# Graph network of four layers: two edge loops with four buffers, and the gathered rows of layer 3 added by TensorE

### Which function is being tuned?

```python
def L0(h, ...):
    Wh = h @ W + b
    Wr, Wc = Wh[row], Wh[col]
    dot = sum(Wr * Wc, -1)
    sim = dot / maximum(norm(Wr) * norm(Wc), EPS)
    base = adj_v * softplus(deg_coeff[0] * deg_v + deg_coeff[1]) * (row != col)
    prop_pos = segment_sum((base * relu(sim))[:, None] * Wc, row)
    prop_neg = segment_sum((base * -relu(-sim))[:, None] * Wc, row)
    return scale * (coeff[0] * prop_pos + coeff[1] * prop_neg + coeff[2] * Wh)

def L3(x, ...):
    edge_input = concatenate([x[row], x[col], edge_attr, d_raw], -1)   # 64 + 64 + 16 + 1
    h = silu(edge_input @ ew1 + eb1)                                   # 128 wide
    m_ij = silu(h @ ew2 + eb2)
    agg = segment_sum(m_ij, row)
    return x + silu(concatenate([x, agg], -1) @ nw1 + nb1) @ nw2 + nb2

for layer in (L0, L1, L2, L3):
    x = x + layer(relu(layernorm(x)), ...)
```

### Which lines change?

In the loops of layers 0 and 3 the gathered rows, the source rows and the marks get four buffers each; the loops go round in fours, and a load starts when the turn four before it has let its buffer go. The marks are loaded once for both scans, in layer 3 in bfloat16. In layer 0 GpSimd waits for the weights of the turn four before instead of for copies of the gathered norms; these copies and those of the coupling go away, and VectorE reads the norms and the coupling in place. In layer 3 the gathered rows are no longer transposed into a bank of their own: a product with the identity adds them in the bank of the features' product, of which there are now two, and one of VectorE's two additions goes away. Indices are staged once for two turns. In other stages only the start values of a few semaphores change.

In layer 0:

```diff
-        q = two("q", [P, T, 2 * (D + 1)])
-        vr, wide, ob = two("vr", [P, T, 2, D]), two("wide", [P, T, 2, D]), two("ob", [P, UE])
-        fm, sm, a, a2, b, prod, seg = (two(n, [P, UE]) for n in ("fm", "sm", "a", "a2", "b", "prod", "seg"))
-        den, rcp, sim, pos, mix, wgt = (sb(n, [P, T * 2]) for n in ("den", "rcp", "sim", "pos", "mix", "wgt"))
+        def many(n, name, shape, dt=F32):
+            return [sb(f"{name}{s}", shape, dt) for s in range(n)]
...
         @block.sync
...
-                if used(g.q):
-                    sp.wait_ge(S["filled"], g.n + 1)
...
-
-            def marks(buf, g, sem):
-                sp.dma_start(buf[g.s][:, :], spread_marks(c.same, g.n)).then_inc(S[f"{sem}{g.s}"], 16)
...
-            def body(g):
-                rows_and_marks(g)
-                if used((g - 1).q):
-                    sp.wait_ge(S["seg_made"], g.n)
-                    waited(sp, S["sync_waited"])
-                marks(sm, g - 1, "sm_in")
...
+                if g.late(4):
+                    sp.wait_ge(S["seg_made"], g.n - 3)
+                half_marks(sp, marks[g.s], c.same, g, S[f"marks_in{g.s}"])
...
         @block.gpsimd
         def _(pool):
-            with pool.Fori(0, HU // 2) as i:
-                for s in range(2):
-                    g = 2 * i + s
-                    pool.wait_ge(S["staged"], g + 2)
-                    pool.wait_ge(S["t_up"], g + 1)
-                    pool.wait_ge(S["norms_kept"], g + 1)
-                    waited(pool, S["pool_waited"])
-                    for h in range(2):
-                        for k in range(T):
-                            nc.gpsimd.indirect_dma_start(
-                                q[s][:, k, h * (D + 1):(h + 1) * (D + 1)], None, c.normed_rows[h],
-                                bass.IndirectOffsetOnAxis(idx[s][:, k, h:h + 1], 0)).then_inc(S[f"gathered{s}"], 16)
+            def body(g):
+                pool.wait_ge(S["staged"], g.q2 + 1)
+                if g.late(4):
+                    pool.wait_ge(S["weights_made"], g.n - 3)
+                waited(pool, S["pool_waited"])
+                for h in range(2):
+                    for k in range(T):
+                        nc.gpsimd.indirect_dma_start(
+                            q[g.s][:, k, h * (D + 1):(h + 1) * (D + 1)], None, c.normed_rows[h],
+                            bass.IndirectOffsetOnAxis(idx[g.s // 2][:, h, g.s2 * T + k:g.s2 * T + k + 1], 0))\
+                            .then_inc(S[f"gathered{g.s}"], 16)
...
             def weigh(g):
-                st = Steps(dve, S["step"], 1 + PER * g.n)
-                dve.wait_ge(S["rooted"], g.n + 2)
-                dve.wait_ge(S["coupled"], g.n + 2)
-                dve.wait_ge(S["norms_kept"], g.n + 3)
-                st.run(v.tensor_tensor(den[:, :], rt[g.s][:, :], norm[g.s][:, :, :].rearrange("p k h -> p (k h)"), ALU.mult))
+                st = Steps(dve, S["step"], PER * g.n)
+                dve.wait_ge(S["rooted"], g.n + 1)
+                if g.late(1):
+                    dve.wait_ge(S["weights_made"], g.n)
+                if g.late(2):
+                    dve.wait_ge(S["weights_up"], g.n - 1)
+                st.run(v.tensor_tensor(den[:, :].rearrange("p (k h) -> p k h", h=2),
+                                       rt[g.s2][:, :].rearrange("p (k h) -> p k h", h=2),
+                                       q[g.s][:, :, 0:2 * (D + 1):2 * D + 1], ALU.mult))
                 st.run(v.tensor_scalar(den[:, :], den[:, :], COS_EPS, None, ALU.max))
                 st.run(v.reciprocal(rcp[:, :], den[:, :]))
-                st.run(v.tensor_tensor(sim[:, :], rcp[:, :], sums_ps[g.s][:, T * 2:T * 4], ALU.mult))
...
-                v.tensor_tensor(wide[g.s][:, :, :, :].rearrange("p k h d -> p (k h) d"), spread(mix[:, :], D),
-                                spread(cpl[g.s][:, :, :].rearrange("p k h -> p (k h)"), D), ALU.mult)\
+                v.tensor_tensor(wide[g.s2][:, :, :, :],
+                                spread(mix[:, :].rearrange("p (k h) -> p k h", h=2), D),
+                                spread(shared[:, :, bass.ds(g.n * T, T)].rearrange("p h k -> p k h"), D), ALU.mult)\
                     .then_inc(S["weights_made"], 1)
```

Of the new buffers there:

```diff
+        idx = many(2, "idx", [P, 2, 2 * T], I32)
+        q = many(4, "q", [P, T, 2 * (D + 1)])
+        vr = many(4, "vr", [P, T, 2 * D])
+        marks = many(4, "marks", [P, UE])
+        rt = many(2, "rt", [P, T * 2])
+        wide, ob = many(2, "wide", [P, T, 2, D]), many(2, "ob", [P, UE])
+        a, a2, b, prod, seg = (many(2, n, [P, UE]) for n in ("a", "a2", "b", "prod", "seg"))
+        den, rcp, sim, pos, mix = (sb(n, [P, T * 2]) for n in ("den", "rcp", "sim", "pos", "mix"))
```

In layer 3:

```diff
-        fm, sm, a, part, total, hid, msg, seg = (two(n, [P, UE]) for n in
-                                                 ("fm", "sm", "a", "part", "total", "hid", "msg", "seg"))
-        ft, pre, my, ot = (local.enter_context(nc.psum_tensor("l3_p" + n, [P, UE], F32)) for n in
-                           ("ft", "pre", "my", "ot"))
-        qt, vt = ([local.enter_context(nc.psum_tensor(f"l3_{n}{s}", [P, UE], F32)) for s in range(2)]
-                  for n in ("qt", "vt"))
+        def many(n, name, shape, dt=F32):
+            return [sb(f"{name}{s}", shape, dt) for s in range(n)]
+
...
+        pre, vt = ([local.enter_context(nc.psum_tensor(f"l3_{n}{s}", [P, UE], F32)) for s in range(2)]
+                  for n in ("pre", "vt"))
...
             def body(g):
-                rows_and_marks(g)
-                if used((g - 1).q):
-                    sp.wait_ge(S["seg_made"], g.n)
-                    waited(sp, S["sync_waited"])
-                marks(sm, g - 1, "sm_in")
-
-            zero = Turn(0, 0)
-            rows_and_marks(zero)
-            body(zero + 1)
-            body(zero + 2)
-            turns(sp, body, 3, LOOPS - 1, UNITS)
-            sp.wait_ge(S["seg_made"], UNITS)
-            marks(sm, Turn(UNITS // 2 - 1, 1), "sm_in")
+                if g.late(4):
+                    sp.wait_ge(S["t_up"], g.n - 3)
+                waited(sp, S["sync_waited"])
+                sp.dma_start(rec[g.s][:, :, :], unit_rows(c.records, g)).then_inc(S[f"feat_in{g.s}"], 16)
+                sp.dma_start(vr[g.s][:, :, :], unit_rows(c.src_wide, g)).then_inc(S[f"rows_in{g.s}"], 16)
+                if g.late(4):
+                    sp.wait_ge(S["seg_made"], g.n - 3)
+                waited(sp, S["sync_waited"])
+                sp.dma_start(marks[g.s][:, :], c.same16[bass.ds(g.n * UE, UE), :].rearrange("e o -> (e o)")
+                             .partition_broadcast(P)).then_inc(S[f"marks_in{g.s}"], 16)
...
         @block.gpsimd
         def _(pool):
-            with pool.Fori(0, UNITS // 2) as i:
-                for s in range(2):
-                    pool.wait_ge(S["staged"], 2 * i + s + 2)
-                    pool.wait_ge(S["t_up"], 2 * i + s + 1)
-                    waited(pool, S["pool_waited"])
-                    for k in range(T):
-                        nc.gpsimd.indirect_dma_start(
-                            q[s][:, k, :], None, c.node_wide,
-                            bass.IndirectOffsetOnAxis(idx[s][:, k:k + 1], 0)).then_inc(S[f"gathered{s}"], 16)
+            def body(g):
+                pool.wait_ge(S["staged"], g.q2 + 1)
+                if g.late(4):
+                    pool.wait_ge(S["pre_up"], g.n - 3)
+                waited(pool, S["pool_waited"])
+                for k in range(T):
+                    nc.gpsimd.indirect_dma_start(
+                        q[g.s][:, k, :], None, c.node_wide,
+                        bass.IndirectOffsetOnAxis(idx[g.s // 2][:, g.s2 * T + k:g.s2 * T + k + 1], 0))\
+                        .then_inc(S[f"gathered{g.s}"], 16)
+
+            for n in range(4):
+                body(quad(n))
+            quads(pool, body, 4, UNITS)
...
             def feature_turn(g):
-                pe.wait_ge(S[f"feat_in{g.s}"], 16 * (g.q + 1) + 1)
...
             def turn(g):
+                pe.wait_ge(S[f"rows_in{g.s}"], 16 * (g.q + 1))
+                if g.late(2):
+                    pe.wait_ge(S["summed"], g.n - 1)
+                for k in range(T):
+                    mm = t.transpose(by_tile(vt[g.s2][:, :])[:, k, :], vr[g.s][:, k, :], c.ident[:, :])
+                mm.then_inc(S["t_up"], 1)
+
+            def features(g):
+                pe.wait_ge(S["feat_kept"], g.n + 1)
+                if g.late(2):
+                    pe.wait_ge(S["summed"], g.n - 1)
+                t.matmul(pre[g.s2][:, :], w_attr, feat[g.s2][:, :], start=True, stop=True)
                 pe.wait_ge(S[f"gathered{g.s}"], 64 * (g.q + 1))
-                pe.wait_ge(S[f"rows_in{g.s}"], 16 * (g.q + 1) + 1)
-                if used(g.q):
-                    pe.wait_ge(S["part_made"], g.n)
-                for rows, up in ((q, qt), (vr, vt)):
-                    for k in range(T):
```

(145 more changed lines are left out.)

372 lines of the change are left out of this document (161 added, 211 removed).

### Where does the old version spend its time?

The page is one execution under the profiler, slowest core; times in us unless marked ns, Lnnn a source line. Parts: engine busy times, 40 slices in busy tenths (PEclk is TensorE's granted clock), DMA queues, the critical chain, the costliest instruction groups (busy, mean ns, idle before and its releaser), DMA issues. The chain is left out here.

```text
span 14553.1 us, 176766 instructions
## 1 busy us (share of the span) xinstructions
PE 7399.2 (51%) x36526; PEld 5937.6 (41%) x36526; DVE 6585.7 (45%) x18929; ACT 2587.6 (18%) x8234; POOL 9211.9 (63%) x8457
## 2 busy tenths in 40 slices
PE   3555555555555554255555533111113737787775
PEld 2444444444444443255555532111112424444443
DVE  5744444444444443144444442222224826666663
ACT  0011111111111111011111110000001514444442
POOL 0388888888888884566666651777774036666663
PEclk9999999999999999555555555555556958888896
DMA  1133333333333333333333321444445817777773
GB/s 55 26 58 58 58 58 58 57 58 58 58 58 58 58 57 42 93 103 103 104 103 104 102 74 59 102 101 103 101 103 144 289 57 231 232 228 226 229 231 106
DMA packets 1612739, 1529.15 MB, mean 105 GB/s; under 512 B 917387, under 2 KB 1034336, under 8 KB 1610282
## 3 DMA queue, kind: packets, MB, share of 16 engines
q1 hardware_dynamic: 1016058, 966.68, 22.1%
q0 software_dynamic: 451200, 297.17, 15.6%
q10 hardware_dynamic: 145440, 264.83, 4.9%
HBM read 1001.01 MB, written 526.79 MB: 105 GB/s over the span
## 5 line engine op out<-in xcount | busy, mean ns | idle before, releaser
L654 POOL DMA_INDIRECT agg_part<-sums,row x1616 | 2534.7, 1568 | 1077.9 <-ACT rec L501 585.8
L1025 POOL DMA_INDIRECT l_q<-normed_rows,l_idx x1616 | 1601.2, 991 | 1040.6 <-issue 679.0
L1967 POOL DMA_INDIRECT l_q<-node_wide,l_idx x1616 | 1625.7, 1006 | 810.1 <-issue 532.3
L546 PE MATMUL picks<-hist_now,pick 104*128 104x64 f32 x3232 | 1090.9, 441 | 1996.2 <-ACT hist_now L506 1977.4
L1509 POOL DMA_INDIRECT l_q<-node_rows,l_idx x1616 | 1525.8, 944 | 572.6 <-issue 533.4
L657 POOL DMA_INDIRECT records<-rec,place x1616 | 1575.9, 975 | 492.2 <-issue 492.2
L546 PEld LDWEIGHTS picks<-hist_now,pick 104*128 104x128 f32 x3232 | 829.0, 317 | 2182.8 <-ACT hist_now L506 2163.7
L1523 PE MATMUL l_qt<-ident,l_q 128*128 128x128 f32 x808 | 224.4, 433 | 1765.3 <-DMA l_q<-node_rows,l_idx 1765.3
L613 DVE CUSTOM_DVE_ANT_0 junk<-picks,shot_lo 128x64 f32<-128x64 f32 x1616 | 266.0, 221 | 1566.2 <-PE picks L546 1566.2
L1569 DVE TENSOR_TENSOR_SCAN l_a<-l_fm,l_a,l_vt 128x512 f32<-128x512 f32 x202 | 258.4, 1279 | 1504.0 <-PE l_vt L1523 1504.0
L1040 PE MATMUL l_qt<-ident,l_q 128*128 128x128 f32 x808 | 224.5, 433 | 1343.3 <-DMA l_vr<-src_rows 1094.2
(11 more groups left out here) (349 smaller groups left out, 18383.5 us busy)
## 6 DMA issues: line engine op xcount, KB each, us to landing
l_fm<-same_as_before SPq DMA_DIRECT2D x808, 256.0 KB
l_sm<-same_as_before SPq DMA_DIRECT2D x606, 256.0 KB
src_wide<-row_zeros SPq DMA_DIRECT2D x404, 256.0 KB
l_vr<-src_rows SPq DMA_DIRECT2D x404, 256.0 KB, 15.7
l_vr<-src_wide SPq DMA_DIRECT2D x404, 256.0 KB
seg_wide<-l_ob ACTq DMA_DIRECT2D x404, 256.0 KB
src_rows<-row_zeros SPq DMA_DIRECT2D x404, 128.0 KB
seg_rows<-l_ob ACTq DMA_DIRECT2D x202, 256.0 KB, 5.7
```

Source lines behind the costliest of these rows:

```text
L546: t.matmul(picks[:, k * LO:(k + 1) * LO], pick[s][:, k * P:(k + 1) * P], table[k % 2][:, :], start=True, stop=True).then_inc(S["picked"], 1)
L654: nc.gpsimd.indirect_dma_start(c.agg_parts[n], bass.IndirectOffsetOnAxis(row[s][:, k:k + 1], 0), sums[s][:, k, :], None, compute_op=ALU.ad ...
L1025: nc.gpsimd.indirect_dma_start(q[s][:, k, h * (D + 1):(h + 1) * (D + 1)], None, c.normed_rows[h], bass.IndirectOffsetOnAxis(idx[s][:, k, h ...
L1967: nc.gpsimd.indirect_dma_start(q[s][:, k, :], None, c.node_wide, bass.IndirectOffsetOnAxis(idx[s][:, k:k + 1], 0)).then_inc(S[f"gathered{s ...
```

### How fast was the old version?

| | before |
|---|---|
| time, median of 3 (lowest, highest) | 14576.63 us (14572.01, 14595.28) |
| profiled execution: its own time | 14554.86 us |
| profiled execution: span of the profile | 14553.1 us |
| busy TensorE, VectorE, ScalarE, GpSimd | 7399.2, 6585.7, 2587.6, 9211.9 us |
| busy shares of the same | 51%, 45%, 18%, 63% |
| gathers of layer 0, first to last start | 6030.3 to 8584.1 us |
| gathers of layer 2's first loop | 9075.0 to 11154.8 us |
| gathers of layer 3 | 11947.7 to 14323.6 us |

### What was expected?

The prediction took GpSimd's gathers to bound layer 0 (gain 370 us) and TensorE to bound layer 3 (gain 55); together 425 us off 14,577, forecast 14,155 us, range 13,990 to 14,340.

### What happened to the run time?

Run time went down by 4.6%.

The changed kernel took 13,914.23 us (median of 4 runs, 13,880.71 to 13,922.79) against 14,584.22 us before: a ratio of 0.9537, with a 95% interval of 0.9518 to 0.9555.

A forecast was written before the change was run, and what follows sets the result against it.

The forecast's parts named there:

- the size of layer 0's gain: Layer 0's first-to-last gathers: four buffers bring 2,570 us down to 2,200, a gain of 370 us.
- GpSimd as the limit there: Layer 0: GpSimd's gathers set the pace once buffered; TensorE (1,433 us) and VectorE (1,131 of 2,570) are far from full.
- The step that failed: Layer 3: TensorE becomes the limit at about 5.75 us a unit, 2,320 us, so the gain is only some 55 us.
- a gap of 0.33 to 0.42: Layer 0: gap added to the gather's own 0.99 us, giving 2,130 to 2,280 us for 1,616 gathers.
- TensorE's 4.65 us of before: Layer 3: TensorE busy 1,878 of 2,377 us, 4.65 us in each of 404 units, the base for its new load.
- the four transposes of gathered rows: Layer 3: transposes that the products replace, costing TensorE 0.73 us of a unit.
- eight passes of products: Layer 3: float32 products, two passes each, priced at 1.82 us by eight such weight loads elsewhere.
- GpSimd's floor: Layer 3: 1.34 us for each of 1,616 gathers, 2,160 us, below TensorE's 2,320.
- VectorE is off the path: Layer 3: VectorE's lost addition is off the limiting path; no gain was counted for it.
- The slow side: Layer 3: products and weight loads do not overlap, TensorE 7.5 us a unit, 3,040 us, whole 14,870; chance of slower 0.04.

### Why was the prediction wrong?

The forecast was 14,155 us, 425 less, with 13,990 as the lower bound; the kernel took 13,914, 670 less. The direction, the size of layer 0's gain and GpSimd as the limit there were right. The step that failed is that in layer 3 TensorE becomes the limit.

- **Main cause.** In the loops of layers 0 and 3 GpSimd no longer waits between its indirect gathers. It has 1,616 in each; one takes 0.94 us undisturbed and 0.30 us pass before the next. The gaps between them fell by 461 us in layer 0 and by 259 in layer 3, to 492 in both, and the gathers themselves grew by 44 and 54. So layer 0 went from 2,554 to 2,136 us and layer 3 from 2,376 to 2,171, 1.32 and 1.34 us a gather, which is the mean gather (1.018 and 1.039 us) and the gap. These two make 622 of the 674 us between the profiled executions.
- **Layer 0: right in size, and the buffers were only one of two sufficient reasons.** The prediction let four buffers take layer 0 down to the gather's own 0.99 us plus a gap of 0.33 to 0.42, 2,130 to 2,280 us, and took 2,200. It came out at 2,136, at the lower end, and that by luck: the gap was shorter than either bound, 0.305, and the gather longer, 1.018. Nor did it need the buffers. The change also loads the marks as two loads of 64 partitions instead of one whose outermost dimension is 2. With that alone in the kernel before, two buffers and all, layer 0 took 2,157 us: the source rows' load, queued behind the marks, landed after 3.8 us instead of 15.7, and TensorE's transposes, GpSimd's condition for the next gathers, came in time. The trace of before had it: of TensorE's idle time in 2 ms of layer 0, 882.9 us ended with the landing of the source rows, and SyncE took 5.1 us to issue one such load against 0.33 in layer 2. With the slow form back in the changed kernel, once a turn, layer 0 still took 2,151 us, so that the rest of the change, four buffers and single loads with it, would have done it too.
- **Layer 3: the step that failed.** For a unit of 512 edges the prediction took TensorE's 4.65 us of before, replaced the four transposes of gathered rows (0.73 us) by eight passes of products (1.82) and came to 5.75, above GpSimd's floor of 2,160/404 = 5.35. TensorE in fact takes 1,862/404 = 4.61 us, and GpSimd with 5.37 stays the limit. Two terms were off. The products were to add 1.09 us, by weight loads of another stage; they add 0.27 (4.34 us with VectorE's additions put back in the changed kernel, 4.61 with the products), for the eight passes take 490.5/404 = 1.21. And the rest was carried over at the old clock, with no gain: the same work that took 4.65 us at a granted clock of 0.88 of full speed takes 4.34 at 0.94, as more of it runs at 2.4 and less at 1.2 GHz; 4.65 x 0.88/0.94 is 4.35. A pass of 512 columns over the features, 725 ns before, took 641 after the change. It is not the products that raised the clock, since 0.94 was granted without them too (0.95 with them). It went with the stretch in every run: 0.88 at 2,376 us, 0.90 to 0.91 at 2,315 to 2,353, 0.93 at 2,281, 0.94 to 0.96 at 2,144 to 2,210; what raised it was not isolated. The gain was thus GpSimd's whole wait, 205 us and not 55.
- **What put the time outside the range.** Layer 3's 150 us alone would have left it at about 14,000, just inside. Layer 0 gave 47 us more than the 370 forecast, and the work behind layer 3's last gather took 41 us less in the profiled execution, for which the prediction had no term; whether that belongs to the change is open.
- **The products bring nothing here.** With VectorE's additions put back in the changed kernel, layer 3 took 2,144 us, 27 fewer than with the products, all of it in the gathers' own time, and the whole 13,885 us, inside the interval of the changed kernel. VectorE is off the path, as the prediction had it, but for the gathers that it stretches (last section), and TensorE is too.
- **Layer 3's 205 us have no single owner.** Of the 259 us of gaps beyond 0.30 us each, the trace of before puts 167 where the copy of the indices came last, 46 where TensorE's transposes of the unit two before did, and 42 in 14 gaps of another kind (below). With four slots of indices alone in the kernel before, the first kind was gone, but 163 us then waited for the transposes, and the stretch was only 38 to 61 us shorter. With the loads alone as changed (four buffers of source rows and marks, marks once and in bfloat16) it was 72 to 95 shorter. Taken out of the changed kernel one at a time, deeper staging of the indices was worth 17 us of gaps and four buffers of gathered rows 24. So the waits stand behind one another, and it takes depth in all of them to reach the floor. How the 205 divide between order, depth and bytes of the loads stays open; with half the bytes of the marks alone the stretch was 24 to 47 us shorter, hardly more than its scatter.
- **The slow side did not come.** The prediction's way to be slower wanted the eight passes and their weight loads to take turns, 3.6 us a unit. They overlap: TensorE is busy 4.61 us a unit with products and 3.03 (1,222/404) with weight loads, 7.64 together, in units that take 5.37.

### What carries over to other kernels?

Look at the landing time and the issue time of a load before buying buffers for it: 15.7 us to landing where 3.8 are possible is a fault in the queue, here of the load ahead of it, and its repair was a few lines. Where one engine issues every gather, first find its floor (0.94 us a gather and 0.30 between two here) and price any change by the distance to it; the work moved between two engines off the path was worth nothing here. A wait that is taken away can uncover another of the same size, so look in the trace for what would have come second. A loop that waits less may also get a higher clock, so that an engine's old times do not carry over unchanged: here 4.34 us a unit at 0.94 instead of 4.65 at 0.88.

### What was not expected of the hardware?

The form of one load slowed another: 256 KB of rows took 5.1 us to issue and 15.7 to land behind marks loaded as 2 x 64 partitions, 0.35 and 3.8 behind the same bytes as two loads of 64.

Some of VectorE's work stretches the gathers. Their median stays at 944 to 946 ns in every run, but 291 of the 1,616 of layer 3 after the change took over 1.0 us, up to 1.94, which is most of the difference between the mean of 1,039 ns and the 944 of layer 2 (about 154 us in all). Each of the 291 was running when VectorE ended the scan that sums the messages, had begun about 0.25 us or more before that, and ended 0.75 to 0.77 us after it, as here (start, us):

```profile
12626.40 1.28 DVE L2104 TENSOR_TENSOR_SCAN l_seg<-l_marks,l_seg,l_msg 128x512 f32<-128x512 bf16 x1 [1.28 <-ACT l_msg L2042]
12626.79 1.65 POOL L1936 DMA_INDIRECT l_q<-node_wide,l_idx  x1 [0.30 <-issue]
12627.60 1.25 DVE L2090 TENSOR_TENSOR_SCAN l_a<-l_marks,l_a,l_vt 128x512 f32<-128x512 bf16 x1
```

That scan has both inputs, marks and messages, in SBUF, the on-chip working memory. The other scan (L2090) takes the rows from PSUM, the memory that TensorE writes: of 359 gathers that were running at its end none took over 1.0 us. The same holds for the 184 long gathers of layer 3 before and the 301 with VectorE's additions put back; in layer 0 all 366 after the change lie across the end of the messages' scan (169) or of the product that spreads the weights (197), whose inputs are in SBUF too. This is read from the order of times; no run moved one of these instructions.

Some gaps came at even distances: before, 14 in each of the gather loops of layers 0, 2 and 3, of 2.1 to 5.6 us, each 112 gathers after the last. The changed kernel has none in layers 0 and 3 and 14 in layer 2, of 3.7 to 6.0 us, so that the loop from which the prediction read GpSimd's pace is not quite its floor. What causes them was not tried.
